# Three projection units widened by transfers, three squared layers rounded by transfers, and fourth powers added two layers at a time

## The chip, the cores and the metric

The kernel runs on all 8 cores of one Trainium2 chip. The batch of 32 sequences is split, 4 to each core, with no exchange between cores. The time is the device time of the slowest core, in microseconds (us), over whole executions. Each core has TensorE (PE, matrix products), VectorE (DVE), ScalarE (ACT), GpSimd (POOL) and SyncE (SP), which run their own instruction streams in order and wait for one another by semaphores. Transfers are carried by 16 transfer engines per core, fed by queues.

## The reference

For each sequence a subject's 64 x 64 matrix is picked by an index and applied, with a bias, to x (64 x 512). The result goes through a feed-forward block with ternary weights, and is added to x:

```python
def _ternary_weight(w, group_size):            # group of 64
    scale = jnp.clip(jnp.mean(jnp.abs(wg), axis=-1, keepdims=True), 1e-08, None)
    q = jnp.clip(jnp.round(wg / scale), -1.0, 1.0)
    ...
w1 = _ternary_weight(W_fc, GROUP)              # 2048 x 512
h = jnp.einsum('bsd,hd->bsh', x, w1)
h = jnp.square(jax.nn.relu(h))
hn = _rms_norm(h)                              # mean of h*h over the 2048 hidden
w2 = _ternary_weight(W_proj, GROUP)            # 512 x 2048
return jnp.einsum('bsh,dh->bsd', hn, w2)
```

The norm's factor is one number per row, so the kernel multiplies by it at the very end; it needs the sum of h squared, that is of the fourth powers of the relu.

## The kernel before

A core has 256 rows. The 2048 hidden columns are cut into 8 layers of 256 (k = 0 to 7), and each has two weight units of 128 x 1024: `fc k` for the hidden product and `proj k` for the second. `unit_order` (L35) gives the order of the 16 units u: fc 0, 1, 2, proj 0, fc 3, proj 1, fc 4, proj 2, fc 5, proj 3, fc 6, fc 7, proj 4 to 7. So proj 1, 2 and 3 are units 5, 7 and 9, and fc 3 to 7 are units 4, 6, 8, 10 and 11. Every engine runs a loop over slots u = 0 to 15, and in the text "slot 5" is the part of such a loop with u = 5.

Each unit is loaded by a transfer on POOL's queue, which turns float32 into bf16 on its way (`w_raw`). All 16 loads are issued before 13 us. Then VectorE takes the absolute value (`absolute`, L308), TensorE sums it over groups into `mean_ps` (`means`, L442), ScalarE rounds the sums to `level` (L245), VectorE clamps the level and subtracts it from the bits of the weight (`code`, L314, L317), ScalarE makes a digit of it by a Tanh with int16 output (`digits`, L249), and VectorE multiplies digit and level (`final`, L323; L326 for the last two units, in halves) into `w1t` or `w2t`. These two tiles hold float32r, the form in which TensorE multiplies at its fast rate for 32-bit data.

The hidden product (`first_product`, L456) of layer k is followed by ScalarE's four steps: relu (L256), square to `h` (L263), the square again, rounded to float32r, to `h_hi` (`high`, L269), and the fourth power (L275) to `h4`. VectorE's `low` (L339) makes `h_lo` = h - h_hi. `second_product` (L470) multiplies both parts with `w2t` and accumulates over all layers in `acc_ps`. The fourth powers are added up by transfers that accumulate, issued by POOL (L234): for k = 1 to 6, one after the other, each waits for its fourth power and for the landing of the addition before. VectorE adds the last one (`last_fourth_power`, L332), and TensorE sums over the partitions in `sum_squares` (L483), in slot 14 ahead of proj 6. The trace leaves numbers out of names, so `h4` stands in it as `h` and `h4_sum` as `h_sum`.

In slot u TensorE first does the means of unit u + 3, then the product of unit u. VectorE does the code of unit u + 1, the final of unit u, the absolute value of unit u + 3 and the low part of the layer whose hidden unit is u - 2. ScalarE does the level of unit u + 2, the digits of unit u + 1, and the four steps of the layer whose hidden unit is u - 1. All instruction streams are in order, so an instruction that waits holds all behind it on its engine.

## Time and profile before

| | us |
|---|---|
| median of 3 runs | 68.29 (67.57 to 69.7) |
| the profiled execution | 68.63 |
| its span on the slowest core (core 6) | 66.8 |
| spans of the cores | 63.1 to 66.8 |
| busy: TensorE, VectorE, ScalarE, POOL | 52.8, 52.0, 42.1, 15.7 |

The span runs from the first to the last instruction of a core. The profiled execution's own time is 1.8 us longer than the span of its slowest core. Matrix products are pipelined, so that one is shown as starting before the one ahead of it has ended, and a busy TensorE isn't one at its peak. Time in which an engine that isn't the bottleneck sits idle costs nothing.

### The profile page before, as it was taken

How to read it: one execution, taken by the hardware profiler on the slowest of the kernel's cores; microseconds unless marked ns; L12 is line 12 of the kernel's file. 1: busy time of each engine (PE TensorE's matmuls, PEld its weight loads, DVE VectorE, ACT ScalarE, POOL GpSimd, SP SyncE). 2: the span in 40 equal slices, each digit the busy share in tenths (PEclk: the TensorE clock that was granted, in tenths of full speed). 3: DMA queues.
4: the chain of work that ended last, by engine and by line, in shares of the span. 5: the costliest groups of instructions: out<-in, count | busy, mean ns of one | idle time of the engine just before them, and what ended most of it. 6: DMA issues, size and time to landing. Idle time of an engine off the chain costs nothing.

```text
span 66.8 us, 871 instructions; the slowest of 8 cores (63.1 to 66.8 us)
## 1 busy us (share of the span) xinstructions
PE 52.8 (79%) x281; PEld 40.1 (60%) x281; DVE 52.0 (78%) x102; ACT 42.1 (63%) x67; POOL 15.7 (24%) x32
## 2 busy tenths in 40 slices
PE   2999902999079999793949997997997998999800
PEld 1334201998059998580938686694694975698500
DVE  4669502359999929889999999999999999993350
ACT  3400000258386299999999989979999999930000
POOL 3539999500000000050001405040230140004000
PEclk9999965557975799999999999999999999999999
DMA  0698999999997999999740270907245026000035
GB/s 0 155 71 209 206 135 151 172 204 168 167 156 123 172 171 193 180 149 185 137 74 2 37 120 0 157 0 126 36 70 87 10 49 108 0 0 0 0 125 189
DMA packets 4020, 7.16 MB, mean 107 GB/s; under 512 B 560, under 2 KB 560, under 8 KB 4016
## 3 DMA queue, kind: packets, MB, share of 16 engines
q0 software_dynamic: 3168, 5.77, 54.7%
q1 hardware_dynamic: 704, 1.08, 7.9%
q10 hardware_dynamic: 144, 0.26, 1.0%
q8 instruction: 2, 0.03, 0.2%
q14 instruction: 2, 0.02, 0.1%
HBM read 9.21 MB, written 0.52 MB: 146 GB/s over the span
## 4 chain that ended last, share of the span: by engine, by line
issue 22%; DMA 19%; PE 18%; ACT 17%; DVE 17%; POOL 1%; POOLq 1%; DVEq 1%; ACTq 0%
DMA w_raw<-w_units 14%; PE z_ps L456 8%; DMA h_sum<-h 5%; PE mean_ps L442 4%; DVE w_abs L308 3%; ACT z_relu L256 3%; ACT h_hi L269 3%; ACT h L263 3%; ACT w_raw L249 3%; DVE w1t L323 3%; PE acc_ps L470 3%; PE acc_ps L503 3%; DVE w_raw L317 2%; DVE y_lo L345 2%; DVE h_lo L339 2%
## 5 line engine op out<-in xcount | busy, mean ns | idle before, releaser
L456 PE MATMUL z_ps<-y_hi,w1t 128*128 128x256 f32 x64 | 18.4, 319 | 0.0
L249 ACT ACTIVATE w_raw<-w_raw 128x1024 int16<-128x1024 bf16 x16 | 16.8, 1056 | 1.8 <-DVE w_raw L317 1.8
L456 PE MATMUL z_ps<-y_lo,w1t 128*128 128x256 f32 x64 | 16.9, 297 | 0.0
L234 POOL DMA_DIRECT2D h_sum<-h x6 | 5.5, 912 | 36.1 <-ACT h L275 23.6
L245 ACT CAST level<-mean_ps 128x256 bf16<-128x256 f32 (+1 forms) x16 | 7.5, 467 | 10.0 <-PE mean_ps L442 9.9
L470 PE MATMUL acc_ps<-w2t,h_hi 128*128 128x512 f32 x32 | 13.5, 421 | 0.3 <-DVE w2t L323 0.3
L456 PEld LDWEIGHTS z_ps<-y_hi,w1t 128*128 128x128 f32 x64 | 13.1, 204 | 0.7
L456 PEld LDWEIGHTS z_ps<-y_lo,w1t 128*128 128x128 f32 x64 | 13.2, 206 | 0.2
L470 PE MATMUL acc_ps<-w2t,h_lo 128*128 128x512 f32 x32 | 12.7, 395 | 0.0
L317 DVE TENSOR_TENSOR w_raw<-w_raw,level 128x1024 uint16<-128x1024 uint16 x16 | 11.1, 692 | 0.6
L323 DVE TENSOR_TENSOR w1t<-w_raw,level 128x1024 fp32r<-128x1024 int16 x8 | 9.8, 1221 | 0.0
L215 POOL DMA_DIRECT2D w_raw<-w_units x16 | 8.7, 553 | 2.7 <-DMA cond_all<-cond 1.8
L308 DVE TENSOR_SCALAR w_abs<-w_raw 128x1024 int16<-128x1024 int16 x16 | 6.7, 419 | 3.0 <-DMA w_raw<-w_units 3.0
L442 PE MATMUL mean_ps<-w_abs,spread_fc 128*128 128x256 bf16 x32 | 5.1, 291 | 4.9 <-DVE w_abs L308 4.9
L442 PE MATMUL mean_ps<-w_abs,spread_proj 128*128 128x512 bf16 x16 | 5.0, 392 | 4.0 <-DVE w_abs L308 4.0
L323 DVE TENSOR_TENSOR w2t<-w_raw,level 128x1024 fp32r<-128x1024 int16 x6 | 7.3, 1221 | 0.0
L470 PEld LDWEIGHTS acc_ps<-w2t,h_hi 128*128 128x128 f32 x32 | 6.0, 189 | 2.1 <-issue 0.7
L442 PEld LDWEIGHTS mean_ps<-w_abs,spread_fc 128*128 128x128 bf16 x32 | 2.8, 103 | 7.0 <-issue 3.9
L339 DVE TENSOR_TENSOR h_lo<-h,h_hi 128x512 fp32r<-128x512 f32 x8 | 5.5, 687 | 1.6 <-ACT h_hi L269 1.6
L470 PEld LDWEIGHTS acc_ps<-w2t,h_lo 128*128 128x128 f32 x32 | 6.0, 189 | 1.2
L489 PE MATMUL z_ps<-warm 128*128 128x512 bf16 x13 | 5.1, 577 | 1.2 <-DVE warm L349 1.2
L256 ACT ACTIVATE z_relu<-z_ps 128x512 f32<-128x512 f32 x8 | 4.8, 596 | 1.9 <-PE z_ps L456 1.8
(48 smaller groups left out, 50.3 us busy)
## 6 DMA issues: line engine op xcount, KB each, us to landing
w_raw<-w_units POOLq DMA_DIRECT2D x16, 256.0 KB, 14.3
h_sum<-h POOLq DMA_DIRECT2D x6, 256.0 KB, 3.3
x_sb<-x SPq DMA_DIRECT2D x1, 512.0 KB, 6.5
out<-x_sb SPq DMA_DIRECT2D x2, 256.0 KB, 2.1
cond_all<-cond ACTq DMA_DIRECT2D x1, 256.0 KB, 3.4
small_sb<-small SPq DMA_DIRECT2D x1, 35.0 KB, 3.1
```

Of the source, the lines that this page charges most:

```text
L215: pool.dma_start(w_raw[:, u, :], w_units[u]).then_inc(w_in[u], 16)
L234: pool.dma_start(flat(h4_sum, 0), flat(h4, k), accum_op=ALU.add).then_inc(h4_added, 16)
L245: nc.scalar.copy(level[:, u, 0:width(u)], mean_cols(u)).then_inc(level_rounded, 1)
L249: nc.scalar.activation(w_raw[:, u, :].bitcast(I16), w_raw[:, u, :], ACT.Tanh, scale=-CODE).then_inc(digit_ready, 1)
L256: nc.scalar.activation(flat(z_relu, k), flat(z_ps, k), ACT.Relu, scale=1.0 / GAIN).then_inc(relu_done, 1)
L308: nc.vector.tensor_scalar(w_abs[:, u % A_BUFS, :].bitcast(I16), w_raw[:, u, :].bitcast(I16), 0x7FFF, None, ALU.bitwise_and).then_inc(abs_r ...
L317: nc.vector.tensor_tensor(w, w, shared_level(u).bitcast(I16), ALU.subtract).then_inc(code_ready, 1)
L323: nc.vector.tensor_tensor(weights_of(u), digit, shared_level(u), ALU.mult).then_inc(w_final, 1)
L339: nc.vector.tensor_tensor(flat(h_lo, k), flat(h, k), flat(h_hi, k).bitcast(F32), ALU.subtract).then_inc(h_lo_ready, 1)
L442: mm = nc.tensor.matmul(mean_cols(u), spread[:, :], w_abs[:, u % A_BUFS, t * width(u):(t + 1) * width(u)], start=(t == 0), stop=(t == n - 1))
L456: mm = nc.tensor.matmul(z_ps[:, k % 2, j, :], w1t[:, k, t, j * P:(j + 1) * P], part[:, t, :], start=(t == 0 and part is y_hi), stop=(t == ...
L470: mm = nc.tensor.matmul(acc_ps[:, m, :], part[:, k % HILO_BUFS, j, rows], w2t[:, k, j, :], start=(k == 0 and j == 0 and part is h_hi), sto ...
```

## The change

- `final` of units 5, 7 and 9 (proj 1, 2, 3) writes its product back into `w_raw` in bf16. A transfer on POOL's queue then widens it from there into `w2t` (`widen`).
- TensorE multiplies these three units two slots later: proj 1 in slot 7, proj 2 in slot 9, proj 3 in slot 11, ahead of hidden product 7 of that slot. Slot 5 has no product left.
- ScalarE's `high` is left out for layers 3, 4 and 5. A transfer on POOL's queue copies `h` into `h_hi` with rounding (`round_squares`). The low parts of these layers are made in slots 8, 10 and 12 in place of 6, 8 and 10.
- The fourth powers of layers 0 and 1 go straight into the two halves of `h4_sum`. Layers 2 and 3, and then 4 and 5, are each added by one transfer of twice the size; then the odd half is added to the even one, and layer 6 to that. That makes four accumulating transfers (two of 512 KB, two of 256 KB) where there were six.
- `h` has four buffers in place of three, `h4` four in place of three.

On POOL's queue the order is now: slot 5: round 3, add 2 and 3, widen proj 1; slot 7: round 4, widen proj 2; slot 9: round 5, add 4 and 5, widen proj 3; slot 11: add odd to even, add 6.

```diff
+    WIDE, WIDE_LAG = [1, 2, 3], 2
+    CAST = [3, 4, 5]
+    def products_in(slot):
+        late = slot - WIDE_LAG
+        return ([late] if late >= 0 and widened(late) else []) + ([slot] if not widened(slot) else [])
+    def lows_in(slot):
+        return [k for k in range(NP) if unit_of("fc", k) + (4 if k in CAST else 2) == slot]
...
-            for k in range(1, NP - 1):
+            def round_squares(k):
+                pool.wait_ge(h_ready, k + 1)
+                if k >= HILO_BUFS:
+                    pool.wait_ge(out_mm, k - HILO_BUFS + 1)
+                pool.dma_start(flat(h_hi, k), flat(h, k)).then_inc(h_hi_cast[k], 16)
+            def widen(u):
+                k = UNITS[u][1]
+                pool.wait_ge(w_final, finals_by(u, 0))
+                pool.dma_start(w2t[:, k, :, :].rearrange("p j d -> p (j d)"), w_raw[:, u, :]).then_inc(w_wide[k], 16)
+            def add_two(k):
+                pool.wait_ge(h4_ready, k + 2)
+                if k > 2:
+                    pool.wait_ge(h4_added, 16 * (k // 2 - 1))
+                pool.dma_start(both(h4_sum, 0), both(h4, k % 4), accum_op=ALU.add).then_inc(h4_added, 16)
+            def add_odd_to_even():
+                pool.wait_ge(h4_added, 16 * 2)
+                pool.dma_start(flat(h4_sum, 0), flat(h4_sum, 1), accum_op=ALU.add).then_inc(h4_added, 16)
+            def add_one(k):
                 pool.wait_ge(h4_ready, k + 1)
-                if k > 1:
-                    pool.wait_ge(h4_added, 16 * (k - 1))
+                pool.wait_ge(h4_added, 16 * 3)
                 pool.dma_start(flat(h4_sum, 0), flat(h4, k), accum_op=ALU.add).then_inc(h4_added, 16)
+            for u in range(NU):
+                for k in hidden_in(u - 1):
+                    if k in CAST:
+                        round_squares(k)
+                    if k in (3, 5):
+                        add_two(k - 1)
+                if widened(u):
+                    widen(u)
+                for k in hidden_in(u - 1):
+                    if k == 6:
+                        add_odd_to_even()
+                        add_one(k)
...
-                    high(k)
+                    if k not in CAST:
+                        high(k)
                     fourth_power(k)
...
-                if u < NU - SPLIT:
+                if widened(u):
+                    nc.vector.tensor_tensor(tiles(w_raw[:, u, :], u), digit, shared_level(u), ALU.mult).then_inc(w_final, 1)
+                elif u < NU - SPLIT:
...
-                for k in hidden_in(u - 2):
+                for k in lows_in(u):
                     low(k)
...
-                    pe.wait_ge(w_final, finals_by(u, j))
+                    if widened(u):
+                        pe.wait_ge(w_wide[k], 16)
+                    else:
+                        pe.wait_ge(w_final, finals_by(u, j))
```

## Rows read from the trace of the kernel before

**Rows 1.** Busy us (instructions) per engine in stretches; PEclk, DMA share, GB/s at the end.
```profile
30.00:40.00 10.00, 7.97 (x51) 6.18 (x49) 9.70 (x17) 9.74 (x17) 1.10 (x1) 1.00 0.53 94
...
50.00:60.00 10.00, 9.21 (x53) 7.17 (x52) 9.89 (x18) 8.89 (x14) 0.87 (x1) 1.00 0.25 44
```

**Rows 2.** Waits of TensorE, 30 to 66 us: total, times, longest.
```profile
PE mean_ps L442 <- DVE w_abs L308: 3.4, 5, 1.1
```

**Rows 3.** Order of time, TensorE: start, us, line, operation [idle before].
```profile
40.42 0.61 PE L442 MATMUL mean_ps<-w_abs,spread_fc 128*128 128x256 bf16 x4 [0.42 <-DVE w_abs L308]
40.79 0.48 PE L470 MATMUL acc_ps<-w2t,h_hi 128*128 128x512 f32 x1
...
42.82 0.61 PE L442 MATMUL mean_ps<-w_abs,spread_fc 128*128 128x256 bf16 x4
...
45.76 0.61 PE L442 MATMUL mean_ps<-w_abs,spread_proj 128*128 128x512 bf16 x2 [0.41 <-DVE w_abs L308]
...
51.09 0.61 PE L442 MATMUL mean_ps<-w_abs,spread_proj 128*128 128x512 bf16 x2 [0.48 <-DVE w_abs L308]
...
53.49 0.61 PE L442 MATMUL mean_ps<-w_abs,spread_proj 128*128 128x512 bf16 x2
...
56.24 0.47 PE L470 MATMUL acc_ps<-w2t,h_hi 128*128 128x512 f32 x1 [0.28 <-DVE w2t L323]
...
59.26 0.48 PE L470 MATMUL acc_ps<-w2t,h_hi 128*128 128x512 f32 x1
...
62.86 0.40 PE L470 MATMUL acc_ps<-w2t,h_lo 128*128 128x512 f32 x1
```

**Rows 4.** Order of time, VectorE: final, absolute value of unit 9, 16-bit subtraction.
```profile
33.47 1.23 DVE L323 TENSOR_TENSOR w2t<-w_raw,level 128x1024 fp32r<-128x1024 int16 x1
...
37.01 0.42 DVE L308 TENSOR_SCALAR w_abs<-w_raw 128x1024 int16<-128x1024 int16 x1
...
38.20 0.69 DVE L317 TENSOR_TENSOR w_raw<-w_raw,level 128x1024 uint16<-128x1024 uint16 x1
```

**Rows 5.** Order of time, ScalarE: fourth power 1, then square and rounding 3.
```profile
27.99 0.61 ACT L275 ACTIVATE h<-h 128x512 f32<-128x512 f32 x1
...
35.39 0.63 ACT L263 ACTIVATE h<-z_relu 128x512 f32<-128x512 f32 x1
35.93 0.62 ACT L269 ACTIVATE h_hi<-z_relu 128x512 fp32r<-128x512 f32 x1
```

**Rows 6.** Order of time, POOL: the first and third addition, after which wait.
```profile
28.91 0.90 POOL L234 DMA_DIRECT2D h_sum<-h  x1 [16.35 <-ACT h L275]
...
40.47 0.86 POOL L234 DMA_DIRECT2D h_sum<-h  x1 [2.95 <-DMA h_sum<-h]
```

**Rows 7.** Transfers issued from 28 to 30 us: KB, us to landing.
```profile
h_sum<-h POOLq DMA_DIRECT2D x1, 256.0 KB, 6.9
```

**Rows 8.** Page, DMA issues, whole execution: KB each, median us to landing.
```profile
h_sum<-h POOLq DMA_DIRECT2D x6, 256.0 KB, 3.3
```

**Rows 9.** Stretches in which an addition (first two) and the stores run.
```profile
41.30:42.30 1.00, 1.00 (x6) 0.78 (x5) 1.00 (x1) 1.00 (x3) 0.03 (x1) 1.00 0.47 82
42.30:43.30 1.00, 1.00 (x8) 0.61 (x7) 1.00 (x4) 1.00 (x3) 0.00 (x0) 1.00 1.05 180
64.60:65.60 1.00, 0.00 (x0) 0.00 (x0) 0.00 (x0) 0.00 (x0) 0.00 (x0) 1.00 1.03 383
```

**Rows 10.** Order of time, TensorE, early: two gaps of over 2 us.
```profile
11.27 1.01 PE L442 MATMUL mean_ps<-w_abs,spread_fc 128*128 128x256 bf16 x4 [3.07 <-DVE w_abs L308]
...
18.82 0.73 PE L442 MATMUL mean_ps<-w_abs,spread_proj 128*128 128x512 bf16 x2 [2.01 <-DVE w_abs L308]
```

**Rows 11.** Stretches of 1 us behind these gaps; PEclk is third from the end.
```profile
10.00:11.00 1.00, 0.00 (x0) 0.00 (x0) 0.30 (x1) 0.00 (x0) 1.00 (x3) 0.50 1.35 158
20.00:21.00 1.00, 1.00 (x6) 1.00 (x6) 1.00 (x2) 1.00 (x2) 0.00 (x0) 0.50 0.74 111
```

**Rows 12.** Chain that ended last, in order of time: products of layer 0.
```profile
19.55 3.32 PE z_ps L456 x16
```

More of the change, by code:

```diff
@@ L60, in build_adaln_ffn @@
     AHEAD = 3
-    A_BUFS, H_BUFS, H4_BUFS, HILO_BUFS, Z_BUFS = 4, 3, 3, 5, 3
+    A_BUFS, H_BUFS, HILO_BUFS, Z_BUFS = 4, 4, 5, 3
     MEAN_BANKS = 4
@@ L71, in width, with widened, rounded_by_act @@
         return FC if UNITS[u][0] == "fc" else T
+    WIDE, WIDE_LAG = [1, 2, 3], 2
+    CAST = [3, 4, 5]
+    def widened(u):
+        return UNITS[u][0] == "proj" and UNITS[u][1] in WIDE
+    def products_in(slot):
[3 more added lines that the diff above has]
+        return [k for k in range(NP) if unit_of("fc", k) + (4 if k in CAST else 2) == slot]
+    def rounded_by_act(k):
+        return sum(q not in CAST for q in range(k + 1))
     def finals_by(u, j):
@@ L110, in build_adaln_ffn @@
         h_lo = sb("h_lo", [P, HILO_BUFS, 2, ROWS], F32R)
-        h4 = sb("h4", [P, H4_BUFS, 2, ROWS], F32)
-        h4_sum = sb("h4_sum", [P, 1, 2, ROWS], F32)
+        h4_sum = sb("h4_sum", [P, 2, 2, ROWS], F32)
+        h4 = sb("h4", [P, 4, 2, ROWS], F32)
         ones_col = sb("ones_col", [P, 1], F32)
@@ L166, in build_adaln_ffn @@
         w_final = sem("w_final")
+        w_wide = {k: sem(f"w_wide{k}") for k in WIDE}
+        h_hi_cast = {k: sem(f"h_hi_cast{k}") for k in CAST}
         z_mm = sem("z_mm")
@@ L228, in _, with both @@
             nc.gpsimd.memset(minus_half[:, :], -0.5).then_inc(pool_consts, 1)
-            for k in range(1, NP - 1):
+            def round_squares(k):
[7 more added lines that the diff above has]
+                pool.dma_start(w2t[:, k, :, :].rearrange("p j d -> p (j d)"), w_raw[:, u, :]).then_inc(w_wide[k], 16)
+            def both(tile, a):
+                return tile[:, a:a + 2, :, :].rearrange("p k j r -> p (k j r)")
+            def add_two(k):
[7 more added lines that the diff above has]
+            def add_one(k):
                 pool.wait_ge(h4_ready, k + 1)
-                if k > 1:
-                    pool.wait_ge(h4_added, 16 * (k - 1))
+                pool.wait_ge(h4_added, 16 * 3)
                 pool.dma_start(flat(h4_sum, 0), flat(h4, k), accum_op=ALU.add).then_inc(h4_added, 16)
+            for u in range(NU):
[10 more added lines that the diff above has]
+                        add_one(k)
             pool.wait_ge(ms_ready, 1)
@@ L254, in relu @@
                 if k >= Z_BUFS:
-                    act.wait_ge(h_hi_ready, k - Z_BUFS + 1)
+                    act.wait_ge(h_ready, k - Z_BUFS + 1)
+                    act.wait_ge(h_hi_ready, rounded_by_act(k - Z_BUFS))
                 nc.scalar.activation(flat(z_relu, k), flat(z_ps, k), ACT.Relu, scale=1.0 / GAIN).then_inc(relu_done, 1)
@@ L272, in fourth_power @@
                 act.wait_ge(h_ready, k + 1)
-                if k > H4_BUFS:
-                    act.wait_ge(h4_added, 16 * (k - H4_BUFS))
-                nc.scalar.activation(flat(h4_sum if k == 0 else h4, k), flat(h, k), ACT.Square).then_inc(h4_ready, 1)
+                if k >= 6:
+                    act.wait_ge(h4_added, 16)
+                nc.scalar.activation(flat(h4_sum if k < 2 else h4, k), flat(h, k), ACT.Square).then_inc(h4_ready, 1)
             def y_high(bank):
@@ L330, in last_fourth_power @@
                 dve.wait_ge(h4_ready, NP)
-                dve.wait_ge(h4_added, 16 * (NP - 2))
+                dve.wait_ge(h4_added, 16 * 4)
                 nc.vector.tensor_tensor(flat(h4_sum, 0), flat(h4_sum, 0), flat(h4, NP - 1), ALU.add).then_inc(h4_total, 1)
@@ L335, in low @@
                 dve.wait_ge(h_ready, k + 1)
-                dve.wait_ge(h_hi_ready, k + 1)
+                if k in CAST:
+                    dve.wait_ge(h_hi_cast[k], 16)
+                else:
+                    dve.wait_ge(h_hi_ready, rounded_by_act(k))
                 if k >= HILO_BUFS:
@@ L467, in second_product @@
                     rows = slice(m * P, (m + 1) * P)
-                    pe.wait_ge(w_final, finals_by(u, j))
+                    if widened(u):
+                        pe.wait_ge(w_wide[k], 16)
+                    else:
+                        pe.wait_ge(w_final, finals_by(u, j))
                     for part in (h_hi, h_lo):
@@ L512, in _ @@
                     means(u + AHEAD)
-                kind, k = UNITS[u]
-                if kind == "fc":
-                    first_product(k)
-                else:
-                    if k == NP - 2:
-                        sum_squares()
-                    second_product(k)
+                for v in products_in(u):
+                    kind, k = UNITS[v]
+                    if kind == "fc":
+                        first_product(k)
+                    else:
+                        if k == NP - 2:
+                            sum_squares()
+                        second_product(k)
 def build_program(nc, rows, batches, t, n_subj, c, pairs):
```

## The prediction

> **What bounds the kernel now.** I read the page's busy shares, then the table of stretches, the waits of TensorE, the order of time of each engine, and last the transfers. From 30 us on VectorE and ScalarE are almost never idle: 9.70 and 9.74 us of ten between 30 and 40 us, 9.89 and 8.89 between 50 and 60 [rows 1]. TensorE is close behind with 9.21 of ten in the last of these. In all it waits 3.4 us for VectorE's absolute values between 30 and 66 us, five times, at most 1.1 us at once [rows 2]. So VectorE sets the pace, ScalarE has the same period, and TensorE needs only slightly less. A stretch of TensorE's work that holds one projection product and one set of means lasts 2.40 us (40.42 to 42.82), one that holds a hidden product and means 2.40 us (51.09 to 53.49) [rows 3]. Two such make 4.8 us per pair, where the kernel now takes 5.3 us for a pair (40.42 to 45.76 [rows 3]). From 53.49 us on TensorE is nearly unbroken, to its end at 62.86 + 0.40 = 63.26 us [rows 3]. Whatever relieves VectorE can thus win only until TensorE is the bound, and whatever stops TensorE late is paid in full.
>
> **What VectorE and ScalarE save.** The three finals of the widened units write bf16. The cast product with a float32 result takes 1.23 us, the 16-bit tensor operation on the same 1024 columns 0.69 us [rows 4]; I take the second for the new final (bounds: 0.42, the absolute value's row, and 1.23, no gain). That is 3 x 0.54 = 1.6 us off VectorE. ScalarE loses three roundings of 0.62 us each, 0.42 to 0.5 of it net, because the fourth power then follows directly on the square that it waits for [rows 5]: 1.3 to 1.5 us. The same number of low parts stays, three of them two slots later, where VectorE does not have to wait.
>
> **What TensorE gains.** Slot 5 (unit 5, proj 1) holds only means now. Slot 6 needs the absolute value of unit 9, which starts at 37.01 us [rows 4] and comes 0.54 us sooner: 36.5, done 36.9. The hidden product 4 ends 2.5 us later (2.40 and 0.1 until the last result is out), at 39.4, and after the means of unit 10 (0.37, from 40.42 to 40.79 [rows 3]) proj 1 is wanted at 39.7 us. If its weights are there: 2.03 for the product (42.82 - 40.79), 2.40 each for slots 8, 9 and 10, 0.26 for means, so proj 3 is wanted at 49.2. From the start of proj 3 to TensorE's end come 2.0 (proj 3), 2.1 (hidden product 7, 2.40 less its means), 2.4 (slot 12), 3.0 (proj 5 and the sum of squares, 56.24 to 59.26) and 4.0 (59.26 to 63.26) [rows 3]: 13.5 us. The end would be 62.7, against 63.26 now. With every new transfer hidden the gain is 0.6 us, not 1.6, because three products of 2 us were moved behind and two of TensorE's idle stretches with them.
>
> **What the transfers cost.** All are issued on POOL's queue, in its order: in slot 5 rounding 3, the doubled addition of layers 2 and 3, and only then the widening of proj 1; in slot 9 rounding 5, the doubled addition of 4 and 5, then the widening of proj 3. So the widening stands behind two waits for ScalarE and behind the addition's data. That data go in order of issue is seen in the old kernel: the addition issued at 28.91 us landed after 6.9 us, behind the weight loads, where the median of the six is 3.3 [rows 6 to 8].
>
> The price of an addition of 256 KB: issue at 40.47, 0.86 us on POOL [rows 6], data begin about 1.35 us after the issue (the transfer engines are 0.47 busy in the stretch from 41.30 and 1.05 in the next, so 1.52 us of data from about 41.8 [rows 9]), then 0.4 to landing. The doubled one moves twice as much: 3.06 us of data. Lower bound 1.53, if a row's length cost nothing. A plain store moves at 383 GB/s, that is 0.7 us for 256 KB [rows 9]. I take that for a rounding (256 KB in and out). A widening reads 256 KB and writes 512: between 0.7 and 1.5; I take 1.1, as no row decides between what is read and what is written. The Trainium skill ("DMA: Bandwidth & Descriptors", section on the anatomy of one DMA) puts a transfer from this queue at about 2.0 us plus its bytes at 436 GB/s, 2.6 us for one addition, where the trace shows 3.3. By that rule a doubled addition would need little more than the lower bound, and the sum would be about that of the second rival.
>
> First stop, proj 1. The layer 3 square ends at 35.39 + 0.63 = 36.02 us [rows 5]. POOL wakes 0.3 later (as the addition at 28.91 does after the fourth power that ends at 27.99 + 0.61 = 28.60 [rows 5, 6]): rounding 3 issued 36.3, data 37.65 to 38.4. The fourth power ends at 36.65, the addition is issued at 37.0, data 38.4 to 41.45. The widening is issued at 37.9, data 41.45 to 42.55, landed 42.95. TensorE wanted it at 39.7: a stop of 3.2 us. Behind this product in TensorE's queue stand the means of unit 11 and hidden product 5, so VectorE and ScalarE stop with it; nothing covers it.
>
> Second widening (proj 2) has no addition ahead: issued about 41.6, landed about 45, wanted 47.7. Hidden.
>
> Second stop, proj 3. Hidden product 5 now ends at 42.95 + 2.03 + 2.40 + 0.1 = 47.5. Relu and square, two operations of 0.63 us [rows 5], take 1.26, the fourth power 0.64: 49.45. Addition issued 49.75, data 51.1 to 54.15, widening's data to 55.25, landed 55.65. TensorE has 2.40 + 2.40 + 0.26 us of work after 47.4 and wants proj 3 at 52.4: a stop of 3.2 us. End of TensorE 55.65 + 13.5 = 69.1, that is 5.9 us later than now. The later additions (odd onto even, then layer 6) land at about 62, and the sum of squares is wanted after 64, hidden; if they weren't, 3.3 us each.
>
> **The clock.** After TensorE sat idle 3.07 and again 2.01 us its granted clock was 0.50 (1.2 GHz) in the stretches that followed; after the later waits, up to 1.1 us long, it stayed at 1.00 [rows 1, 2, 10, 11]. At the low level the 16 products of layer 0 took 3.32 us [rows 12], against the 2.1 us taken above for the same work at the high one. A drop may outlast the work nearest to it, so I take a little more than this difference, 1.4, to each stop, where both are 3.2 us: 2.8 us (bounds 0 and twice 1.7, half the time that those products took). The Trainium skill ("TensorE: Matmul & The Clock Gate", Part 1) says that the slow clock is the default state, which activity releases and idleness brings back; the trace agrees, with 0.50 behind both gaps.
>
> **Sum.** 5.9 + 2.8 = 8.7 us on the profiled execution's 68.63 (span 66.8 and 1.8 around it), 77.3. The runs' median is 0.3 lower, so **77.0 us**.
>
> **Rivals.** (a) Stops as above, no drop of the clock: 68.3 + 5.9 = 74.2. For it: the granted clock is 1.00 in the stretches from 30 us on, with shorter gaps [rows 1]. Against it: both rows with gaps over 2 us.
> (b) A transfer's cost goes by rows, not by bytes: doubled addition 1.53, widening 0.7. Proj 1 lands at 41.0, hidden product 5 ends at 45.55, proj 3 lands at 51.75, end 65.25: +2.0, 70.3 us. Gaps of 1.3 us then leave the clock alone. Against it: an addition (two streams read) takes 1.52 where a store of the same size takes 0.7.
> (c) Data of one queue don't wait for one another, and a widening goes at once. Issued at 37.9 it lands at 40.35; product 5 ends at 44.9, the second widening of this kind is issued at 48.0 and lands at 50.45. End 63.95: +0.7, 69.0 us, no measurable change. The point from which it decides: proj 1's weights by about 40.4. Against it: the 6.9 us landing.
> (d) The other side: the saving on VectorE arrives whole, 1.6 us, 66.7. It wants proj 1's weights by 39.7 and TensorE faster than its rows. With the weights in time TensorE's own sum gives 67.7. Against it: the widening isn't even issued before 37.9.
>
> **Chances.** Forecast (stops and clock) 0.57, (a) 0.15, (b) 0.15, (c) 0.09, (d) 0.04. About 2% is what a measurement of this kernel can tell from no change. Slower is the forecast, (a) and most of (b): 0.85; within 2% (c) and the rest of (b): 0.12; faster 0.03. The range goes from just under (b), 70.0, to 79.5: a widening of 1.5 us adds 0.8 and the higher clock charge 0.6, and 1 is left for stops on cores with other phases. It leaves out (c) and (d), 0.13, and some 0.05 above.
>
> **What would show it.** TensorE idle for about 3 us before the products of proj 1 and of proj 3, released by the transfer w2t<-w_raw, and none before proj 2; a landing time of over 4 us for widenings 1 and 3; doubled additions with some 3 us of data; granted clock 0.5 behind a stop; VectorE's busy time down by 1.6 us and yet idle from 42 us on. It is wrong if proj 1 starts before 40.5 us, if the doubled addition lands in about 3.3 us, or if TensorE goes without a gap from 37 us.

## The result, and the profile after

The changed kernel takes 79.55 us (median of 4 runs, 78.62 to 80.35), where the kernel before takes 69.0 in all its runs (4, 67.57 to 70.99). The ratio is 1.159 with a 95% interval of 1.132 to 1.187. The forecast was 77.0 with a range up to 79.5; the way was right, the amount too small, and the time lies just outside the range. Executions of one kernel fall into a faster and a slower state: the medians here are over all of them, the ratios over those in the faster state alone, and a kernel with too few of these has no ratio. The profiled execution took 78.88 us, 10.25 more than the profiled one of before.

The page of the changed kernel (span, busy time, and the slices for TensorE, VectorE and the granted clock):

```profile
span 77.1 us, 866 instructions; the slowest of 8 cores (72.6 to 77.1 us)
...
PE 56.7 (74%) x281; PEld 43.4 (56%) x281; DVE 51.3 (67%) x102; ACT 40.7 (53%) x64; POOL 17.2 (22%) x36
...
PE   3999209981999979483780599999319999999900
...
DVE  4489022699993998899999802959999001698160
...
PEclk9999855599569999999999659999975559999999
```

TensorE has holes in the middle of the span, and behind each of them the granted clock (`PEclk`) has a stretch of 5 tenths. Before, from 30 us on, TensorE waited 1.1 us at most for VectorE, and the clock stayed at 1.00 [rows 1, 2]. VectorE's busy time is down from 52.0 to 51.3 us only, where the prediction had 1.6 us less. Its three new finals take 0.69 us each in place of 1.23, as taken. The likely reason for the rest, which no run isolates, is that in a row of instructions each overlaps the next by some 0.1 us, and that with TensorE's stops such rows are broken by idle time.

Waits of TensorE on this core (total, times, longest):

```profile
PE mean_ps L508 <- DVE w_abs L369: 9.5, 7, 3.3
...
PE acc_ps L539 <- DMA w2t<-w_raw: 5.8, 2, 3.2
```

TensorE in order of time (start, us, line, operation, and the idle time before it):

```profile
31.91 0.61 PE L508 MATMUL mean_ps<-w_abs,spread_proj 128*128 128x512 bf16 x2 [1.14 <-DVE w_abs L369]
...
37.18 0.60 PE L508 MATMUL mean_ps<-w_abs,spread_proj 128*128 128x512 bf16 x2 [1.79 <-DVE w_abs L369]
...
39.54 0.61 PE L508 MATMUL mean_ps<-w_abs,spread_fc 128*128 128x256 bf16 x4
43.35 0.76 PE L539 MATMUL acc_ps<-w2t,h_hi 128*128 128x512 f32 x1 [3.20 <-DMA w2t<-w_raw]
...
46.70 0.61 PE L508 MATMUL mean_ps<-w_abs,spread_fc 128*128 128x256 bf16 x4
...
54.27 0.60 PE L508 MATMUL mean_ps<-w_abs,spread_proj 128*128 128x512 bf16 x2 [0.39 <-DVE w_abs L369]
57.51 0.77 PE L539 MATMUL acc_ps<-w2t,h_hi 128*128 128x512 f32 x1 [2.64 <-DMA w2t<-w_raw]
...
64.05 0.61 PE L508 MATMUL mean_ps<-w_abs,spread_proj 128*128 128x512 bf16 x2
```

The row at 31.91 is the means of slot 4, the first point that all the kernels here share. Slot 6 starts at 37.18 behind the empty slot 5. After the means of unit 10 (39.54) proj 1 waits until 43.35, after the means of unit 14 (54.27) proj 3 waits until 57.51; both wait for the widening. Before proj 2 there is no wait. From 43.35 to the next means at 46.70 are 3.35 us for a product that took 2.03 [rows 3], and from 57.51 to 64.05 are 6.54 us for two that take 4.1.

POOL in order of time. The rounding, the doubled addition and the widening of slot 5, then the two transfers of slot 7, then the three of slot 9:

```profile
36.54 0.70 POOL L255 DMA_DIRECT2D h_hi<-h  x1 [23.92 <-ACT h L323]
37.24 0.94 POOL L271 DMA_DIRECT2D h_sum<-h  x1
37.81 0.92 POOL L260 DMA_DIRECT2D w2t<-w_raw  x1
41.29 0.54 POOL L255 DMA_DIRECT2D h_hi<-h  x1 [2.55 <-ACT h L323]
41.82 0.54 POOL L260 DMA_DIRECT2D w2t<-w_raw  x1
50.82 0.54 POOL L255 DMA_DIRECT2D h_hi<-h  x1 [8.46 <-ACT h L323]
51.49 0.89 POOL L271 DMA_DIRECT2D h_sum<-h  x1
52.09 0.82 POOL L260 DMA_DIRECT2D w2t<-w_raw  x1
```

DMA issues of the page (KB each, median us to landing):

```profile
w2t<-w_raw POOLq DMA_DIRECT2D x3, 512.0 KB, 5.3
h_sum<-h POOLq DMA_DIRECT2D x2, 512.0 KB, 4.6
h_hi<-h POOLq DMA_DIRECT2D x3, 256.0 KB, 2.5
```

The widenings of proj 1 and 3 land 5.4 and 5.3 us after their issue, that of proj 2 after 3.3. The doubled addition lands after 4.6, against 3.3 for a single one [rows 8].

Stretches of 1 us (busy us per engine with instructions, then the granted clock, the transfers' share and GB/s):

```profile
42.00:43.00 1.00, 0.00 (x0) 0.00 (x0) 0.96 (x3) 0.87 (x1) 0.36 (x1) 1.00 1.18 387
...
45.00:46.00 1.00, 1.00 (x3) 0.76 (x3) 0.00 (x0) 0.00 (x0) 0.00 (x0) 0.50 0.00 0
47.00:48.00 1.00, 1.00 (x11) 0.99 (x10) 0.23 (x1) 0.66 (x2) 0.00 (x0) 1.00 0.00 0
57.00:58.00 1.00, 0.49 (x1) 0.50 (x2) 1.00 (x3) 0.66 (x1) 0.20 (x1) 0.50 0.27 47
...
62.00:63.00 1.00, 1.00 (x7) 1.00 (x7) 0.00 (x0) 0.00 (x0) 0.00 (x0) 0.50 1.14 195
64.00:65.00 1.00, 1.00 (x7) 0.72 (x6) 0.00 (x0) 0.31 (x1) 0.00 (x0) 1.00 0.00 0
```

Here the clock is 1.00 at the end of the first stop, 0.50 in the product behind it, 1.00 again at 47; and 0.50 from the end of the second stop to past 63, while TensorE is fully busy from 58 on. The other cores do not all do the same. The second drop lasts over 6 us on seven of the eight cores, and some 3 us on core 3. The first lasts some 3 us where it occurs; on core 4 the clock stays at 1.00 behind a stop of 3.21 us. On core 3 there is one more drop, to 0.50 from 34 to 37 us, behind the 1.79 us of idle time in the empty slot 5.

**A measure without the start.** The start of the kernel, up to about 30 us, differs by up to 4 us between the cores of one execution and again between executions. It goes with early drops of the clock: in the kernel before, the means of slot 4 start at 27.9 to 28.5 us on the three cores with a mean clock of 0.973, and at 31.7 on core 6 with 0.923. So I compare kernels also by the time from TensorE's means in slot 4 to VectorE's first output row. Before, on the slowest core, the two ends are

```profile
31.68 0.60 PE L442 MATMUL mean_ps<-w_abs,spread_proj 128*128 128x512 bf16 x2 [1.14 <-DVE w_abs L308]
```

```profile
62.89 1.41 DVE L430 SCALAR_TENSOR_TENSOR x_sb<-acc_ps,rinv,x_sb 128x512 f32<-128x512 f32 x2 [2.18 <-issue]
```

that is 31.2 us; the eight cores give 31.2 to 31.7, seven of them 31.2 to 31.3. In the changed kernel the end is

```profile
73.02 1.41 DVE L496 SCALAR_TENSOR_TENSOR x_sb<-acc_ps,rinv,x_sb 128x512 f32<-128x512 f32 x2 [1.98 <-issue]
```

so 73.02 - 31.91 = 41.1 us, 39.8 to 41.95 over the cores, median 41.1. This "steady part" is 9.9 us longer. The remaining 0.35 us of the 10.25 lie in a start that is 0.2 later and an end that is 0.1 to 0.2 longer.

### The profile page after: what moved, and what is told of

The parts are those of the page before. It is cut to its first block, busy times and chain, and to the rows that moved or that the text cites. A ratio compares the mean times of both kernels' runs of the same rounds, so it can differ in the third digit from the quotient of the medians.

```text
span 77.1 us, 866 instructions; the slowest of 8 cores (72.6 to 77.1 us)
## 1 busy us (share of the span) xinstructions
PE 56.7 (74%) x281; PEld 43.4 (56%) x281; DVE 51.3 (67%) x102; ACT 40.7 (53%) x64; POOL 17.2 (22%) x36
## 4 chain that ended last, share of the span: by engine, by line
issue 30%; DMA 23%; ACT 14%; PE 12%; DVE 12%; POOL 3%; POOLq 1%; DVEq 1%
DMA w_raw<-w_units 12%; PE z_ps L522 7%; DMA h_sum<-h 6%; DMA h_sum<-h_sum 4%; PE mean_ps L508 3%; ACT h L323 3%; DVE w1t L386 3%; ACT z_relu L316 3%; ACT w_raw L308 2%; DVE w_abs L369 2%; PE acc_ps L572 2%; DVE w_raw L378 2%; ACT h_hi L329 2%; DVE y_lo L411 2%; ACT h_sum L335 1%
## 5 line engine op out<-in xcount | busy, mean ns | idle before, releaser
L539 PE MATMUL acc_ps<-w2t,h_hi 128*128 128x512 f32 x32 | 15.3, 478 | 5.8 <-DMA w2t<-w_raw 5.8
L522 PE MATMUL z_ps<-y_hi,w1t 128*128 128x256 f32 x64 | 19.1, 326 | 0.0
L522 PE MATMUL z_ps<-y_lo,w1t 128*128 128x256 f32 x64 | 17.6, 306 | 0.0
L522 PEld LDWEIGHTS z_ps<-y_hi,w1t 128*128 128x128 f32 x64 | 14.0, 218 | 0.8 <-issue 0.2
L539 PE MATMUL acc_ps<-w2t,h_lo 128*128 128x512 f32 x32 | 14.3, 446 | 0.0
L522 PEld LDWEIGHTS z_ps<-y_lo,w1t 128*128 128x128 f32 x64 | 13.8, 216 | 0.3
L375 DVE TENSOR_SCALAR level<-level 128x256 bf16<-128x256 bf16 (+1 forms) x16 | 4.2, 262 | 11.9 <-ACT level L304 11.8
L539 PEld LDWEIGHTS acc_ps<-w2t,h_hi 128*128 128x128 f32 x32 | 7.1, 221 | 8.3 <-issue 3.5
L255 POOL DMA_DIRECT2D h_hi<-h x3 | 1.8, 595 | 34.9 <-ACT h L323 34.9
L539 PEld LDWEIGHTS acc_ps<-w2t,h_lo 128*128 128x128 f32 x32 | 7.2, 224 | 1.5
```

The source lines that it names most:

```text
L522: mm = nc.tensor.matmul(z_ps[:, k % 2, j, :], w1t[:, k, t, j * P:(j + 1) * P], part[:, t, :], start=(t == 0 and part is y_hi), stop=(t == ...
L539: mm = nc.tensor.matmul(acc_ps[:, m, :], part[:, k % HILO_BUFS, j, rows], w2t[:, k, j, :], start=(k == 0 and j == 0 and part is h_hi), sto ...
```

## The experiments

Each time stands beside that of the kernel before on the same chip. The steady part is the median over the cores, with its extremes where they differ by more than 0.5 us.

| kernel | time, us | before, us | steady part, us |
|---|---|---|---|
| before | 69.0 | | 31.2 |
| changed | 79.55 | 69.0 | 41.1 (39.8 to 42.0) |
| e3, both stops filled | 73.81 | 69.37 | 37.4 (37.3 to 37.9) |
| e10, second stop filled | 76.58 | 68.88 | 39.5 (39.0 to 40.6) |
| e12, half additions | 74.95 | 68.88 | 36.5 (34.8 to 38.4) |
| e2, widening between | 72.9 | 69.37 | 35.4 (34.0 to 36.2) |
| e1, widening first | 72.8 | 69.37 | 34.4 (32.5 to 36.9) |
| e9, single additions | 78.37 | 68.88 | 42.4 (42.0 to 44.4) |
| e4, no widening | 72.33 | 69.37 | 35.4 (33.0 to 37.9) |
| e8, widening alone, first | 72.27 | 68.84 | 36.1 (32.9 to 37.8) |
| e7, roundings alone | 68.76 | 68.84 | 32.1 (31.2 to 33.0) |
| e5, first, halves on TensorE | 69.84 | 68.84 | 33.15 |
| e6, the same, slot 5 filled | 69.24 | 68.84 | 31.6 (31.6 to 33.2) |
| e11, no widening, halves on VectorE | 69.37 | 68.88 | 32.0 |
| e13, first, filled, halves on VectorE | 68.52 | 69.03 | 31.45 |

### The clock: TensorE kept busy in the stops

```diff
+            BUSY = {5: (4, 13), 9: (6, 11)}      # second kernel: {9: (6, 11)}
...
                 for v in products_in(u):
                     kind, k = UNITS[v]
+                    if v in BUSY:
+                        pe.wait_ge(relu_done, BUSY[v][0])
+                        for _ in range(BUSY[v][1]):
+                            nc.tensor.matmul(warm_ps, warm[:, 0:P], warm[:, :], start=True, stop=True)
```

> The changed kernel with idle products of zeros (13 ahead of proj 1, 11 ahead of proj 3, into a free bank) in the stops, some 0.22 us each, so that TensorE is busy while it waits. It computes nothing more that is used. If the low clock after a stop is caused by TensorE's idleness: the clock stays at 1.00, proj 1 takes 2.0 us in place of 3.35, proj 3 and hidden product 7 together 4.1 in place of 6.5, so 3.7 us less, about 75.8 us. Rival (the clock falls for another cause, such as the load before): no change within 1 us, 79 us.

Measured: 73.81 us, ratio to before 1.060 (1.047 to 1.074). TensorE's products of proj 1 and of proj 3 in order of time, on the slowest core:

```profile
41.92 0.47 PE L539 MATMUL acc_ps<-w2t,h_hi 128*128 128x512 f32 x1 [0.39 <-DMA w2t<-w_raw]
...
54.93 0.47 PE L539 MATMUL acc_ps<-w2t,h_hi 128*128 128x512 f32 x1 [0.50 <-DMA w2t<-w_raw]
```

The weights come about as late as they did; only TensorE's idle time is gone. The granted clock was 1.00 on all eight cores from 30 us to the end of TensorE's work (below, the mean over the whole span, with the early drop that every kernel has):

```profile
core 0: 70.1 us, clock 0.951
...
core 6: 71.9 us, clock 0.952
```

The steady part is 41.1 - 37.4 = 3.7 us shorter, which is the number expected from the trace. The medians of the runs differ by 5.7. In the profiled executions (78.88 and 73.69 us) 3.8 of the 5.2 us stand in the steady part of the slowest cores, and 1.4 in the start (slot 4 at 31.91 us against 30.49), which the filled stops come after and cannot have changed; for the other executions the split isn't known. So TensorE's idleness brings the low clock, and both drops together cost 3.7 us or a little more: from the means of unit 14 to proj 3 pass 3.5 us here (median of the cores) where the changed kernel has 3.3, so part of the gain was lost to weights that landed later.

> The changed kernel with the idle products of zeros only in the second stop (11 ahead of proj 3), none in the first. It prices the two drops of the clock apart. By the trace of the changed kernel the second costs 2.4 us (57.51 to 64.05 at the low level in place of 4.1 us) and the first 1.3 (3.35 in place of 2.03). So 2.4 us or a little more under the changed kernel, 1.3 over the kernel with both stops filled: 75 to 77 us. Rival (both drops cost the same, as the prediction charged): half of the way between the two.

Measured: 76.58 us, steady part 39.5. That is 1.6 us under the changed kernel and 2.1 above the one with both filled, so the split of 2.4 and 1.3 did not hold. Two things are different. On the slowest core 16.1 us pass from the start of proj 1 (43.49) to that of proj 3 (59.61), where the changed kernel has 14.2: on this core and on core 6 the first drop lasted 6.8 us, over proj 1 and hidden product 5, and not 3.4 as on the other six. As the first stop is 3.2 to 3.3 us long on all eight, a drop's length is not fixed by its stop. On the other six cores the first drop is as short as in the changed kernel, and the 2.1 us are only in part its price: the second widening landed 5.8 to 6.2 us after its issue, where the changed kernel has 5.3 to 5.4 on seven cores, and from the means of unit 14 to proj 3 pass 4.0 us in the median, not 3.3. Why it landed later is open. The sum of 3.7 us rests on all eight cores; the split was not settled.

### The stops: what the widening waits for on POOL's queue

```diff
                 for k in hidden_in(u - 1):
                     if k in CAST:
                         round_squares(k)
-                    if k in (3, 5):
-                        add_two(k - 1)
                 if widened(u):
                     widen(u)
+                for k in hidden_in(u - 1):
+                    if k in (3, 5):
+                        add_two(k - 1)
```

> In each slot POOL issues the rounding, then the widening, then the doubled addition. It keeps the wait for the square ahead of the widening and takes only the addition's data (and its wait for the fourth power) from ahead of it. If the addition's data are most of each stop: proj 1 landed at about 41.1 us where it is wanted at 39.7, a stop of 1.4 us, and none at proj 3; no drop of the clock; 69.5 to 71 us. Rival (it is the late issue, behind the square, that counts): stops of over 2.5 us remain and the clock falls, 75 us or more.

Measured: 72.9 us, ratio 1.040 (1.024 to 1.055), so the stops were the main cost, as forecast, but the time is 2 us over the expected one. The two places where TensorE waits now, on the slowest core:

```profile
39.34 0.47 PE L540 MATMUL acc_ps<-w2t,h_hi 128*128 128x512 f32 x1 [0.45 <-DMA w2t<-w_raw]
...
59.96 1.02 PE L553 MATMUL mean_ps<-ones_col,h_sum 128*128 128x1 f32 x8 [2.46 <-DVE h_sum L396]
```

The stop at proj 1 is 0.45 us (1.4 expected), none is left at proj 3. In their place TensorE waits 2.46 us for the fourth powers before the sum of squares. Behind this wait the granted clock fell to 0.50 for over 3 us on seven of the eight cores, though "no drop" was expected; the steady part is 34.0 us on the eighth and 35.4 to 36.2 on the seven. I had left that wait out of this expectation, though I had written it into the next one.

```diff
+                if widened(u):
+                    widen(u)
                 for k in hidden_in(u - 1):
                     if k in CAST:
                         round_squares(k)
                     if k in (3, 5):
                         add_two(k - 1)
-                if widened(u):
-                    widen(u)
```

> In each slot POOL issues the widening ahead of the rounding and the doubled addition; all else as changed. My theory (a widening is late because it is issued behind waits for ScalarE and its data behind the doubled addition's): proj 1 is widened at about 34.5 us and landed by 38, wanted at 39.7; both stops go and the granted clock stays at 1.00 behind 30 us. TensorE's end is then near 63, plus up to 1.2 us because the chain of four additions now ends at about 58 us where the last fourth power is wanted at about 57. That is 68.5 to 70 us where before is 69.0, some 10 us under the changed kernel. Rival (putting three products two slots late is what costs, as TensorE has them all at its end): slots 7, 9 and 11 still overload, 72 us or more.

Measured: 72.8 us (71.24 to 74.28), well above the 68.5 to 70 expected. TensorE on the slowest core:

```profile
35.24 0.71 PE L508 MATMUL mean_ps<-w_abs,spread_proj 128*128 128x512 bf16 x2 [1.79 <-DVE w_abs L369]
...
59.27 1.63 PE L552 MATMUL mean_ps<-ones_col,h_sum 128*128 128x1 f32 x8 [1.68 <-DVE h_sum L395]
```

The widenings land in time and no product waits. Two things remain. The first is the empty slot 5, 1.79 us idle: on this core the clock fell behind it, and hidden product 4 ran at the low level (35.50 to 39.1 in place of some 2.1 us). The second is the chain of additions: VectorE's last one waits for the landing, and TensorE for VectorE:

```profile
58.43 0.69 DVE L395 TENSOR_TENSOR h_sum<-h_sum,h 128x512 f32<-128x512 f32 x1 [1.49 <-DMA h_sum<-h]
```

Behind this wait the clock fell as well, on five of the eight cores; on this one it is 0.50 from 60 to 66 us. On cores 0, 1 and 5, where it stayed up behind both, the steady part is 32.5, 32.5 and 33.2 us against 36.9 here. Most of what this core lost is thus again the clock.

The rival that moved products cost 72 us or more gets the time right and the reason wrong: there is no overload at slots 7, 9 and 11, as the later kernels show by taking the two waits away.

```diff
-                pool.dma_start(both(h4_sum, 0), both(h4, k % 4), accum_op=ALU.add).then_inc(h4_added, 16)
+                pool.dma_start(flat(h4_sum, 0), flat(h4, k), accum_op=ALU.add).then_inc(h4_added, 16)
```

> The changed kernel where the two doubled additions move only half (256 KB in place of 512 KB, layers 3 and 5 are left out of the norm's sum; nothing else changes). It measures how much of a stop is the addition's data. My theory: 1.5 us less of data ahead of the widening of proj 1 and of proj 3, both stops shorter by 1.5 us, 3 us in all, and with stops of 1.7 us the clock falls less: 73 to 76 us. Rival (cost goes by rows, or the late issue is all): stops as long as they were, 79 us.

Measured: 74.95 us, ratio 1.108 (1.102 to 1.113). Proj 1 and proj 3 on the slowest core:

```profile
41.31 0.47 PE L539 MATMUL acc_ps<-w2t,h_hi 128*128 128x512 f32 x1 [2.06 <-DVE h_lo L405]
...
55.06 0.47 PE L539 MATMUL acc_ps<-w2t,h_hi 128*128 128x512 f32 x1 [2.05 <-DMA w2t<-w_raw]
```

The stops are 2.06 and 2.05 us where they were 3.20 and 2.64. The widenings land 4.3 and 4.7 us after their issue in place of 5.4 and 5.3. So the addition's data do stand ahead of the widening's, but halving them gave 1.1 and 0.6 us here, not 1.5; on five of the eight cores the second stop was 1.4 to 1.5 us, that is 1.1 to 1.2 less. The steady part is 4.6 us shorter in the median, and what the stops don't account for is the clock: it fell behind both stops on two cores (37.8 and 38.4 us), behind one on four, and behind none on two (34.8 us). (The wait at 41.31 is put down to VectorE's low part; the widening, issued at 36.90, landed at 41.2.)

```diff
-                    if k in (3, 5):
-                        add_two(k - 1)
+                    if 1 <= k <= NP - 2:
+                        pool.wait_ge(h4_ready, k + 1)
+                        if k > 1:
+                            pool.wait_ge(h4_added, 16 * (k - 1))
+                        pool.dma_start(flat(h4_sum, 0), flat(h4, k), accum_op=ALU.add).then_inc(h4_added, 16)
```

> The changed kernel with the doubled additions undone: six single ones, one after the other, each behind the rounding and ahead of the widening of its slot. My theory (a widening is late by what POOL's queue makes it wait for): the addition of layer 3 waits for the landing of layer 2's, about 40, so the widening of proj 1 is issued at about 41 and lands at about 44.5, a first stop of 4.5 us or more, longer than with doubled additions, and the second like it: 79 us or more. Rival (only the doubled size makes it late): both stops shorter by 1.5 us, 75 us.

Measured: 78.37 us, ratio 1.160 (1.148 to 1.171), the same as the change, a little under the expected bound. Proj 1 and proj 3 on the slowest core:

```profile
45.08 0.77 PE L538 MATMUL acc_ps<-w2t,h_hi 128*128 128x512 f32 x1 [6.19 <-DMA w2t<-w_raw]
...
58.35 0.47 PE L538 MATMUL acc_ps<-w2t,h_hi 128*128 128x512 f32 x1 [1.51 <-DMA w2t<-w_raw]
```

The first stop is 6.19 us, longer than expected, the second 1.51, shorter (POOL did not wait for a landing there, so only one addition of single size stood ahead). So the wait on POOL's in-order queue counts at least as much as the size of what is ahead. Against the changed kernel the ratio is the same and the steady part 1.3 us longer: in this order no gain or loss of the doubled additions can be told from the times.

### The parts alone

The change with no unit widened (`WIDE` empty):

> No unit is widened (VectorE writes all finals in float32r, products in their own slots); roundings by transfer and doubled additions stay. My theory: no stop of TensorE at products, but the additions end late: the doubled one of layers 4 and 5 lands at about 52, odd to even at 55.7, layer 6 at 59, where the last fourth power is wanted at 57.6; so the sum of squares is up to 1.7 us late, 69 to 71 us. Rival (the additions are hidden): 69.0 us or 0.5 less by ScalarE's saving.

Measured: 72.33 us, 3 over before, by the mechanism named but twice its size. TensorE before the sum of squares, slowest core:

```profile
60.11 1.32 PE L552 MATMUL mean_ps<-ones_col,h_sum 128*128 128x1 f32 x8 [3.51 <-DVE h_sum L395]
```

The last addition was issued at 55.88 us and VectorE waited 3.39 us for it, TensorE 3.51. On cores 1, 5 and 7 TensorE waited 1.8 us, the amount expected. The difference is the doubled addition of layers 4 and 5: it landed after 4.6 us on these three, and after 6.5 on the slowest core, 5.4 to 6.8 on the other four; why is open. The clock also fell behind the wait on six cores. The tail of two dependent additions thus costs 1.8 us or more as soon as nothing else is late. In the changed kernel the two stops hid it.

The kernel before with only the roundings moved (`WIDE` empty, single additions):

> The kernel before with only the three roundings moved from ScalarE to transfers (no widening; fourth powers added one by one as before). VectorE sets the pace there, so ScalarE's 1.3 to 1.5 us are worth little: 68.4 to 69.4 us where before is 69.0. If the roundings, ahead of each addition on POOL's queue, make the chain of six additions late (it had about 1 us to spare): up to 2 us more, 71 us, with the last fourth power waiting for the transfer.

Measured: 68.76 us (67.51 to 69.84) against 68.84: nothing, as expected. Its steady part is 0.9 us longer in the median: VectorE waited 1.32 us for a rounding that POOL had issued behind an addition.

The kernel before with only the widenings, each issued ahead of its slot's addition (`CAST` empty, single additions):

> The kernel before with only the three widenings, each issued ahead of its slot's addition, products two slots later; ScalarE rounds all layers, fourth powers added one by one. My theory: VectorE's 1.6 us are saved but TensorE is the bound: at best 0.6 us under before, 68.4; but POOL's wait for the final ahead of each addition and 1.3 us of data more in each may make the chain of additions late by 1 to 2 us: 69 to 71 us. Rival (VectorE's saving arrives whole): 67.4 us.

Measured: 72.27 us, ratio 1.056 (1.041 to 1.071), above both theories. POOL in order of time:

```profile
35.02 1.13 POOL L292 DMA_DIRECT2D h_sum<-h  x1 [8.47 <-DMA h_sum<-h]
35.58 1.12 POOL L260 DMA_DIRECT2D w2t<-w_raw  x1
```

The addition in slot 3 waits for the landing of the first one, which stands behind the weight loads; the widening of proj 1 stands behind that wait, though it is ahead of its own slot's addition. TensorE stopped 3.39 us at proj 1. Being first in one's slot isn't enough when an earlier slot's wait is still open.

### Taking the two remaining waits away

```diff
                     if k == 6:
-                        add_odd_to_even()
                         add_one(k)
...
-                    for j in range(2):
-                        mm = nc.tensor.matmul(ms_ps[:, m:m + 1], h4_sum[:, 0, j, m * P:(m + 1) * P], ones_col[:, :],
+                    for s, j in [(s, j) for s in range(2) for j in range(2)]:
+                        mm = nc.tensor.matmul(ms_ps[:, m:m + 1], h4_sum[:, 1 - s, j, m * P:(m + 1) * P], ones_col[:, :],
```

> As e1 (widening issued first), and the odd half of the fourth powers isn't added to the even one: layer 6 is added as soon as layers 4 and 5 have landed, and the sum of squares on TensorE takes both halves (8 small products in place of 4). In e1 the last fourth power waited 1.5 us for the additions and TensorE 1.7 us for it. My theory (the additions' chain is what stops TensorE in e1): this stop goes, 0.5 us of small products come, so 1.2 us or more under e1's 72.8: 70 to 71.5 us. Rival (the end is set by TensorE's work moved behind): no change against e1.

Measured: 69.84 us, ratio 1.011 (0.995 to 1.027), steady part 33.15. TensorE no longer waits before the sum of squares, so the chain of additions was what stopped it there. The median is 3 us under the kernel with widening first; of the steady part's median 1.3 us are gone, of its highest 3.8 (36.9 to 33.2). Here is something new (TensorE around the sum of squares, then two stretches of the same core):

```profile
57.77 1.92 PE L551 MATMUL mean_ps<-ones_col,h_sum 128*128 128x1 f32 x16
...
60.34 0.63 PE L538 MATMUL acc_ps<-w2t,h_hi 128*128 128x512 f32 x1
...
64.20 0.40 PE L538 MATMUL acc_ps<-w2t,h_lo 128*128 128x512 f32 x1
```

```profile
58.00:59.00 1.00, 1.00 (x12) 1.00 (x11) 1.00 (x3) 0.66 (x1) 0.00 (x0) 1.00 0.00 0
61.00:62.00 1.00, 1.00 (x3) 0.75 (x3) 0.00 (x0) 0.00 (x0) 0.11 (x1) 0.50 0.00 0
```

Behind the 16 instructions with one column each the clock is 0.50 on six cores; on cores 1 and 4 it fell behind the empty slot 5 instead. On the core shown a product takes 0.43 us from start to start in place of 0.23, though the page shows TensorE busy all the while.

```diff
+                if u == 5:
+                    pe.wait_ge(relu_done, 3)
+                    for _ in range(8):
+                        nc.tensor.matmul(z_ps[:, 0, :, :].rearrange("p j r -> p (j r)"), warm[:, 0:P], warm[:, :],
+                                         start=True, stop=True)
```

> As e5, with 8 idle products of zeros in the empty slot 5. In e1 TensorE sat idle 1.79 us there, and its granted clock was 0.70 between 34 and 38 us. If this gap brings the low clock in some of the cores: the clock stays at 1.00 from 25 us to the end on every core and it is 0.5 to 1.7 us faster than e5, about 69.5 us, near the kernel before. Rival: the gap is harmless, same as e5 within 0.5 us.

Measured: 69.24 us against 68.84, steady part 31.6 on six cores and 33.15 on two, where the clock fell behind the sum of squares. The expectation that it stays up on every core missed; filling the empty slot did remove the drop behind it.

In the next two VectorE adds the odd half to the even one (0.68 us), in place of the transfer and of the larger sum on TensorE:

```diff
+                nc.vector.tensor_tensor(flat(h4_sum, 0), flat(h4_sum, 0), flat(h4_sum, 1), ALU.add).then_inc(h4_total, 1)
+                dve.wait_ge(h4_total, 1)
```

> No widening; roundings by transfer and doubled additions as changed, but the odd half is added to the even one by VectorE (one more 128x512 addition, 0.68 us) instead of by a transfer. Where the additions all went by transfer without widening, TensorE waited 3.5 us for the last of them. With one transfer of 3.9 us less in the chain the last addition lands before it is wanted: that wait goes, VectorE's 0.7 us come: 69 us, the same as before within 1 us. Rival: the wait remains, 71 us or more.

Measured without widening: 69.37 us against 68.88, ratio 1.006 (0.997 to 1.015), as expected. TensorE still waits 0.75 us before the sum of squares, now for VectorE's work.

> As e6 (widening issued first, idle products in the empty slot 5), but VectorE adds the odd half to the even one, so that the sum of squares is 4 small products again and not 8. In e5 the 16 one-column instructions of 8 small products took 1.92 us and the granted clock fell to 0.50 behind them, on six of eight cores; in e6 on two. My theory: 0.9 us of small products go and the clock stays at 1.00 to the end, VectorE's 0.7 us are hidden by its idle time: 0.9 to 1.5 us under e6, that is 67.9 to 68.4 us where before is 68.9, the 0.6 us that TensorE's sum gives for hidden transfers. Rival (the small products are not what brings the clock down): as e6, 69.2 us.

Measured: 68.52 us against 69.03, ratio 0.989 (0.975 to 1.003), which can't be told from no change. TensorE and VectorE in order of time, on the slowest core:

```profile
33.62 0.60 PE L509 MATMUL mean_ps<-w_abs,spread_proj 128*128 128x512 bf16 x2 [1.14 <-DVE w_abs L368]
...
60.55 1.02 PE L553 MATMUL mean_ps<-ones_col,h_sum 128*128 128x1 f32 x8 [0.83 <-DVE h_sum L396]
```

```profile
65.06 1.41 DVE L497 SCALAR_TENSOR_TENSOR x_sb<-acc_ps,rinv,x_sb 128x512 f32<-128x512 f32 x2 [2.17 <-issue]
```

The clock was 1.00 on all eight cores from 30 us to the end of TensorE's work. With eight one-column instructions in place of 16 it stays up. The steady part is 65.06 - 33.62 = 31.4 us, alike on all cores (31.43 to 31.47), and still 0.2 longer than before. TensorE waits 0.83 us for VectorE's two additions, which I had called hidden. Without this wait it would be 0.6 us shorter than before, the number that the prediction had for hidden transfers; that is an estimate, and no run shows it.

## Why the prediction was right or wrong

- **What bounds the kernel, and the small worth of VectorE's relief:** held. With every widening in time, no stop and no drop of the clock, nothing can be measured (0.989, 0.975 to 1.003); this last kernel has the change's three parts, but another order on POOL's queue, a filled slot 5 and one addition on VectorE. The new final takes 0.69 us, as taken. VectorE's busy time fell by 0.7 us, not by 1.6.
- **The two stops, their places and lengths:** held. Proj 1 started at 43.35 us (42.95 forecast), 3.20 us of idle time (3.2). Proj 3 waited 2.64 us from the last means' end, 3.0 from when it could start (3.2), and proj 2 not at all. With the clock held up, the steady part is 37.36 - 31.23 = 6.1 us longer, where the sum said 5.9. That the starting times agree so well is in part luck: the slowest profiled core after started slot 4 only 0.2 us later than that of before, where cores differ by 4. Rival (b), cost by rows, falls: the doubled addition lands 1.3 us later than a single one, and the stops are long. Its data did cost somewhat less than taken by the run with half additions (1.1 us less at the first stop, 0.5 to 1.2 at the second, not 1.5). Rival (c) falls with 5.4 us to landing against 3.3 for the widening that has no addition ahead.
- **The widening's data:** 1.1 us taken, 1.3 measured, as the time between the landing of the doubled addition (37.24 + 4.7 = 41.9) and that of the widening (43.2).
- **The step that failed: the price of the clock.** The prediction had "1.4, to each stop", 2.8 us in all. It is 3.7 us. The term took as a drop's length the 16 products of layer 0, one product of work. The first drop did go so, with 3.35 us in place of 2.03. The second lasted through two products, 57.51 to 64.05 in place of 4.1 us: 2.4 us. The bound in the text, twice 1.7 = 3.4 us, was too low too. The trace before held the warning. [Rows 11] call both stretches "behind" the gaps, but 10 to 11 us lies inside the first one, which ends at 11.27. That low clock still stood in part of the stretch from 15 to 16, after over 4 us of work:

```profile
15.00:16.00 1.00, 1.00 (x7) 0.93 (x7) 1.00 (x3) 0.73 (x2) 0.00 (x0) 0.62 1.04 145
```

- **Which gaps bring the clock down:** the prediction charged the two stops alone. The empty slot 5, 1.79 us idle, did it too, on one core of the changed kernel, and the first stop of 3.21 us did not on another. On the slowest core the charge fell as assumed.
- **What is left of the miss:** of the 10.25 us between the profiled executions 8.7 were forecast. 0.9 are the clock, 0.2 the stops, and 0.4 the start and the end. The runs' medians are 10.55 apart. The median after lies 0.7 us above its profiled execution, where the forecast put it 0.3 below, so 1.0 of the 2.55 us between 77.0 and 79.55 is the scatter of a few runs and not a term of the sum. That the result fell just outside the range hangs on it.
- **The range** ended at 79.5 and allowed 1 us for cores with other phases. With the clock's term at its measured 3.7, the same sum gives 77.9, inside the range.
- **Hidden chain of additions:** it was hidden, as the prediction said, but only by the stops. Its price when bare was given as 3.3 us each; with nothing widened TensorE waited 3.51 on the slowest core, but 1.8 where the doubled addition landed on time, so the match is luck. It was the next thing late in the kernels that repaired the stops.
- **Left open:** why the second drop lasts twice as long as the first on six of the eight cores, why a stop of 3.2 us brings a short drop, a long one or none, and why the second widening lands up to 0.9 us later in some executions.
- The Trainium skill ("DMA: Bandwidth & Descriptors", anatomy of one DMA) gives 2.0 us plus bytes at 436 GB/s, by which the doubled addition would take an estimated 3.2 us. The trace has 4.6; the measurement decides. The Trainium skill ("TensorE: Matmul & The Clock Gate", Part 1) says that the slow clock is the default, which activity releases and idleness brings back. The kernel with filled stops agrees: its clock stays at 1.00, and it is 3.7 us shorter.

## What to carry to other kernels

A queue with waits in it is an engine of its own: before work is moved to it, list what stands ahead of each item, in this slot and in earlier ones, and when the last wait ahead ends. Here issuing three transfers earlier in their slots was worth 7 us, and taking one dependent transfer off the end another 3; part of both is the clock. Where a change leaves TensorE idle for 2 to 3 us, add the clock behind it as a cost of its own, and don't cap it at the next product; an empty slot of 1.8 us did it too on some cores. Keeping TensorE busy with products nobody reads gave it back here.

## What the runs showed of the hardware that I had not expected

- The clock can fall behind work that the page shows as busy: behind 16 one-column instructions in 1.92 us it was 0.50 on six of eight cores, and on two with slot 5 filled. Behind eight in 1.02 us it fell on none, in the kernel before and in the last one.
- A drop of the clock can last through 6 us of work: 0.50 from 57 to 63 us, with products from 57.51 us on.
- The same stop can bring different drops: with the first one left open and the second filled, it was 3.2 to 3.3 us on all eight cores, and the drop behind it 3.4 us on six and 6.8 on two.
- Without the start, and with the clock up, a kernel repeats to 0.1 us on all eight cores (31.43 to 31.47 us in the last kernel), where its runs scatter by 3.5.
